# A decoder block on one core: low halves of the expert weights and the pair sums of local attention's second half formed by adding transfers, with the instruction streams reordered

### Which function is being tuned?

```python
x = x + local_attention(layernorm(x))     # windows of 10 and 20 tokens, 8 heads of 4 each
x = x + cross_attention(ctx[:1024 keys used, causal], layernorm(x), Wq)
x = x + experts(layernorm(x))

# local attention, per branch (window w), hd = 4
q, k, v = split((xw @ qkv_w + qkv_b).reshape(..., 3, heads, hd))
attn = einsum("bnqhd,bnkhd->bnhqk", q * hd ** -0.5, k) + bias      # a sum over hd = 4 products
out  = einsum("bnhqk,bnkhd->bnqhd", softmax(attn), v)

# experts: 8 of them and the shared one, HID = 256
h1 = gelu(einsum("td,edh->teh", flat, w1) + b1)
expert_out = einsum("teh,ehd->ted", h1, w2) + b2
mixed = einsum("ted,te->td", expert_out, top2_weights)
```

### What was edited?

- Low halves of w1 and w2: ScalarE writes -high into the low buffer (`w1_minus`, `w2_minus`), and two transfers for each weight, issued by GpSimd, add the weight to it (`w1_rest`, `w2_rest`). VectorE's six subtractions are gone. Waits for a whole low half now count 32 of the transfers' semaphore.
- Pair sums of half 1, both branches: a transfer issued by GpSimd adds elements 2, 3 onto elements 0, 1 (`second_pairs`). Half 0's stay on VectorE.
- The gates' loads share semaphores between the halves where they share a buffer.
- All engines get a new order: among others `xs_begin` goes from before the first product to after half 0's values, `window_product(1, 1)` ahead of half 0's second weighted product, `narrow` to the head of GpSimd's stream and `clear` behind `second_pairs(1)`; w2's high copy goes earlier.

```diff
+            def w1_minus():
+                act.wait_ge(w1_high_ready, 1)
+                act.activation(w1_lo[:], w1_hi[:].bitcast(F32), ACT.Copy, scale=-1.0).then_inc(minus_ready, 1)
+
+            def w2_minus():
+                act.wait_ge(w2_high_ready, 1)
+                act.wait_ge(wv_ps[0], HALVES)
+                act.activation(w2_lo[:], w2_hi[:].bitcast(F32), ACT.Copy, scale=-1.0).then_inc(minus_ready, 1)
...
+        CUTS = ((0, 5), (5, EX))
+        LOWS = 16 * len(CUTS)
...
+            def w1_rest():
+                pool.wait_ge(minus_ready, 1)
+                for a, z in CUTS:
+                    pool.dma_start(w1_lo[:, a:z].bitcast(F32), moe_w1_sb[:, a:z], accum_op=ALU.add).then_inc(w1_low_ready, 16)
+
+            def w2_rest():
+                pool.wait_ge(minus_ready, 2)
+                for a, z in CUTS:
+                    pool.dma_start(w2_lo[:, a:z].bitcast(F32), moe_w2_sb[:, a:z], accum_op=ALU.add).then_inc(w2_low_ready, 16)
+
+            def second_pairs(b):
+                pool.wait_ge(product_ready, 2 - b)
+                pool.dma_start(prod[b][1][:, 0:2, :], prod[b][1][:, 2:4, :], accum_op=ALU.add).then_inc(paired[b], 16)
+
             rstd0_pow(0)
-            clear()
             rstd0_pow(1)
             rstd1_pow(0)
             rstd1_pow(1)
+            narrow()
             xn_tiles()
+            w1_rest()
+            second_pairs(1)
+            clear()
+            second_pairs(0)
...
             rstd4_pow(3)
+            rstd2_pow(1, 0)
             xs_add(1, 0)
-            rstd2_pow(1, 0)
+            w2_rest()
             rstd3_pow(1, 0)
...
-            def w1_low(a):
-                dve.wait_ge(w1_high_ready, 1)
-                n = EX // W1_CUTS
-                e = slice(a * n, (a + 1) * n)
-                dve.tensor_tensor(w1_lo[:, e], moe_w1_sb[:, e], w1_hi[:, e].bitcast(F32),
-                                  ALU.subtract).then_inc(w1_low_ready, 1)
...
                 if (b, h) == (0, 1):
-                    dve.wait_ge(w1_low_ready, W1_CUTS)
+                    dve.wait_ge(w1_low_ready, LOWS)
...
-                    dve.wait_ge(w2_low_ready, W1_CUTS)
+                    dve.wait_ge(w2_low_ready, LOWS)
...
-            xs_begin()
             bias_low()
             window_product(1, 0)
-            window_pairs(1, 0)
+            window_pairs(1)
             window_product(0, 0)
-            w1_low(0)
-            window_pairs(0, 0)
+            window_pairs(0)
             window_scores(1, 0)
             window_scores(0, 0)
             window_weighted(1, 0)
+            value_add(1, 0)
+            window_product(1, 1)
             window_weighted(0, 0)
             value_add(0, 0)
-            value_add(1, 0)
-            window_product(1, 1)
+            window_values(1, 0)
             window_values(0, 0)
-            window_values(1, 0)
-            w1_low(1)
-            w1_low(2)
-            window_pairs(1, 1)
+            xs_begin()
             window_product(0, 1)
             xc_add(0)
-            window_pairs(0, 1)
             xp_add(0, 0)
...
-            w2_low(0)
             xf_low(0, 0)
+            xf_low(0, 1)
             router_logits(0)
-            xf_low(0, 1)
             xp_norm(1, 0)
             router(0)
-            w2_low(1)
-            w2_low(2)
+            x1_moments(1, 0)
             moe_low(0, 0, 0)
-            x1_moments(1, 0)
```

More of the change, by code:

```diff
@@ L257, in decoder_layer @@
         gates_stored = sem("gates_stored")
-        ld_gate = [[sem(f"ld_gate_{h}_{e}") for e in range(E)] for h in range(HALVES)]
+        ld_gate = [sem(f"ld_gate_{n}") for n in range(E + E // 2)]
         stored = sem("stored")
@@ L406, in gate, with gate_signal @@
             return gates_late[:, e - 1, :] if e <= E // 2 else gates[:, e - 1 - E // 2, :]
+        def gate_signal(h, e):
+            if h == 0:
+                return e - 1
+            return E + e - 1 if e <= E // 2 else e - 1 - E // 2
         def parts(h, e):
@@ L993, in _ @@
             softmax(7)
-            moe_gelu(0, 5, 0)
             moe_gelu(0, 5, 1)
+            moe_gelu(0, 6, 0)
+            moe_high(0, 4)
             pT_copy(7)
-            moe_high(0, 4)
+            moe_gelu(0, 6, 1)
             moe_high(0, 5)
-            moe_gelu(0, 6, 0)
-            moe_gelu(0, 6, 1)
-            xf_high(1, 0)
[L1002 to L1006, removed]
+            moe_gelu(0, 7, 0)
+            moe_high(0, 6)
+            xfT_copy(1, 0)
+            moe_gelu(0, 7, 1)
+            xfT_copy(1, 1)
+            gelu_table()
+            xf_high(1, 0)
+            xf_high(1, 1)
             moe_gelu(0, 8, 0)
-            xf_high(1, 1)
-            moe_gelu(0, 8, 1)
             router_exp(1)
             moe_high(0, 7)
+            moe_gelu(0, 8, 1)
             moe_gelu(1, 0, 0)
-            moe_high(0, 8)
             wT_copy(1)
             moe_gelu(1, 0, 1)
+            moe_high(0, 8)
             moe_gelu(1, 1, 0)
+            moe_high(1, 0)
             moe_gelu(1, 1, 1)
-            moe_high(1, 0)
             moe_gelu(1, 2, 0)
@@ L1138, in window_product, with window_pairs @@
                 if (b, h) == (0, 1):
[L1140 removed]
+                    dve.wait_ge(w1_low_ready, LOWS)
                 q = qkv[b][h][:, 0:HD]
                 k = qkv[b][h][:, HD:2 * HD]
[L1143 to L1146 removed]
+                product = dve.tensor_tensor(prod[b][h][:, 0:HD, :].rearrange(SHAPE, i=w, h=nh),
+                                            spread(q, 2, w), spread(k, 3, w), ALU.mult)
+                if h:
+                    product.then_inc(product_ready, 1)
+                else:
+                    step(product)
+            def window_pairs(b):
                 settle()
[L1149 removed]
+                dve.tensor_tensor(prod[b][0][:, 0:2, :], prod[b][0][:, 0:2, :], prod[b][0][:, 2:4, :],
                                   ALU.add).then_inc(qk_ready[b], 1)
@@ L1355, in moe_gate @@
                 q = (h * EX + e) * NC + z - 1
-                dve.wait_ge(ld_gate[h][e - 1], 16)
+                dve.wait_ge(ld_gate[gate_signal(h, e)], 32 if h and e > E // 2 else 16)
                 dve.wait_ge(moe_h_ready, q + 1)
@@ L1464, in _ @@
             moe_low(0, 1)
-            moe_gate(0, 2)
-            b2_low()
+            moe_low(0, 2)
             pT_copy(5)
@@ L1470, in _ @@
             moe_gate(0, 3)
+            x2_tile(5)
+            moe_gate(0, 4)
             x2_moments(4)
-            moe_gate(0, 4)
-            x2_tile(5)
+            x2_moments(5)
+            pT_copy(6)
+            row_max(7)
+            moe_low(0, 3)
             x2_norm(4)
[L1475 to L1479, removed]
             x2_tile(6)
+            x2_moments(6)
             pT_copy(7)
+            moe_gate(0, 5)
+            moe_low(0, 4)
+            moe_gate(0, 6)
             x2_norm(5)
-            x2_moments(6)
-            moe_gate(0, 5)
+            x2_tile(7)
             x2_norm(6)
-            moe_low(0, 4)
-            x2_tile(7)
             x2_moments(7)
-            moe_gate(0, 6)
             moe_low(0, 5)
             x2_norm(7)
+            moe_low(0, 6)
+            moe_gate(0, 7)
             xf_low(1, 0)
-            moe_gate(0, 7)
-            moe_low(0, 6)
+            router_logits(1)
             xf_low(1, 1)
-            moe_gate(0, 8)
-            router_logits(1)
             router(1)
             moe_low(0, 7)
+            moe_gate(0, 8)
             moe_low(0, 8)
@@ L1510, in _ @@
             moe_low(1, 4)
-            x3_tiles(0, 0, 4)
             moe_gate(1, 6)
+            moe_low(1, 5)
             moe_gate(1, 7)
-            moe_low(1, 5)
             moe_low(1, 6)
@@ L1517, in _ @@
             moe_low(1, 7)
+            moe_low(1, 8, 0)
             moe_gate(1, 8, 1)
-            moe_low(1, 8, 0)
+            x3_tiles(0, 0, 4)
             moe_low(1, 8, 1)
@@ L1649, in qk_sum @@
                 pe.wait_ge(half_ready, 1)
-                pe.wait_ge(qk_ready[b], h + 1)
+                if h:
+                    pe.wait_ge(paired[b], 16)
+                else:
+                    pe.wait_ge(qk_ready[b], 1)
                 src = prod[b][h][:, n, :]
@@ L1920, in _ @@
             xi_rows(0)
+            idle_first(4)
             xi_rows(1)
+            idle_first(1)
+            idle_first(1)
             idle_first(4)
             idle_narrow(1)
+            idle_first(1)
+            idle_first(1)
             idle_narrow(1)
-            idle_first(1)
+            idle_narrow(1)
             channels(1, 0)
-            idle_narrow(1)
+            query_centre()
             channels(0, 0)
-            idle_first(1)
             qkv_rows(1, 0, 0, 10)
             qkv_rows(1, 0, 10)
-            idle_first(4)
+            idle_first(1)
+            qkv_rows(0, 0, 0, 5)
+            channels(1, 1)
             channels(0, 1)
-            qkv_rows(0, 0, 0, 5)
             qkv_rows(0, 0, 5)
-            channels(1, 1)
-            idle_first(1)
+            proj_up()
```

(121 more changed lines are left out.)

83 lines of the change are left out of this document (38 added, 45 removed).

### What does the profiler show before the change?

The page is one execution under the profiler, slowest core; times in us unless marked ns, Lnnn a source line. Parts: engine busy times, 40 slices in busy tenths (PEclk is TensorE's granted clock), DMA queues, the critical chain, the costliest instruction groups (busy, mean ns, idle before and its releaser), DMA issues.

```text
span 168.0 us, 3149 instructions
## 1 busy us (share of the span) xinstructions
PE 154.1 (92%) x1116; PEld 116.7 (69%) x1121; DVE 140.6 (84%) x250; ACT 103.6 (62%) x186; POOL 50.8 (30%) x62
## 2 busy tenths in 40 slices
PE   0798999999999988899859999999999999999992
PEld 0745885478988457789736766777788778887861
DVE  3886699999897899997698668999888893999972
ACT  3113248323093571855959877995997699899641
POOL 7489999000000697302470030030514000000000
PEclk9999999999999999999995999999999999999999
DMA  5999100000000000000000038400000005821102
GB/s 141 365 292 413 49 4 0 2 4 4 0 0 0 0 6 0 0 0 4 0 0 2 2 93 244 171 0 0 2 4 0 0 0 139 269 102 31 31 0 62
DMA packets 5233, 10.23 MB, mean 61 GB/s; under 512 B 627, under 2 KB 2287, under 8 KB 4962
## 3 DMA queue, kind: packets, MB, share of 16 engines
q1 hardware_dynamic: 4902, 9.74, 18.0%
q10 hardware_dynamic: 316, 0.29, 0.6%
HBM read 9.47 MB, written 0.56 MB: 60 GB/s over the span
## 4 chain that ended last, share of the span: by engine, by line
PE 71%; DVE 16%; issue 4%; DMA 2%; ACT 2%; POOL 2%; POOLq 1%; DVEq 0%; ACTq 0%
PE ps L1530 64%; PE ps L1814 3%; DVE room L1173 2%; DMA x_sb<-in_x 2%; PE ps L1594 2%; DVE xf_lo L1297 2%; DVE room L1180 1%; DVE st L1076 1%; POOLq L94 1%; DVE room L1358 1%; POOL rstd L582 1%; POOL rstd L580 1%; DVE xcT L1210 1%; DVE room L1070 1%; PE ps L1738 1%
## 5 line engine op out<-in xcount | busy, mean ns | idle before, releaser
L1370 DVE TENSOR_TENSOR low<-room,high 128x1024 fp32r<-128x1024 f32 (+1 forms) x20 | 22.1, 1112 | 2.7 <-ACT high L902 2.5
L886 ACT ACTIVATE room<-ps,consts_sb 128x512 f32<-128x512 f32 x36 | 23.2, 682 | 1.6 <-PE ps L1530 1.0
L902 ACT ACTIVATE high<-room 128x1024 fp32r<-128x1024 f32 (+1 forms) x20 | 19.1, 969 | 3.8 <-DVE room L1358 3.1
L580 POOL TENSOR_SCALAR rstd<-mv 128x1 f32<-128x1 f32 (+4 forms) x13 | 5.5, 425 | 45.6 <-DVE mv L1281 31.1
L1530 PE MATMUL ps<-xf_hi,w_hi 128*128 128x512 f32 x36 | 16.5, 458 | 0.0
L1530 PE MATMUL ps<-xf_lo,w_hi 128*128 128x512 f32 x36 | 14.7, 408 | 1.7 <-DVE xf_lo L1297 1.7
L592 POOL TENSOR_SCALAR xn<-x_sb,mv,rstd 128x128 f32<-128x128 f32 x8 | 15.8, 1979 | 0.0
L1358 DVE TENSOR_TENSOR room<-room,gates 128x1024 f32<-128x1024 f32 (+1 forms) x13 | 14.7, 1136 | 0.7 <-ACT room L886 0.7
L582 POOL TENSOR_TENSOR rstd<-rstd,minus_half 128x1 f32<-128x1 f32 (+4 forms) x18 | 14.7, 817 | 1.9
L1530 PE MATMUL ps<-high,w_hi 128*128 128x512 f32 x36 | 14.6, 406 | 0.0
L1530 PE MATMUL ps<-xf_hi,w_lo 128*128 128x512 f32 x36 | 14.4, 399 | 0.0
(11 more groups left out here) (211 smaller groups left out, 373.5 us busy)
## 6 DMA issues: line engine op xcount, KB each, us to landing
gates<-gate_rows SPq DMA_DIRECT2D x12, 256.0 KB, 5.8
moe_w_sb<-in_moe_w SPq DMA_DIRECT2D x2, 1152.0 KB, 11.8
ffn_hids<-gate_rows SPq DMA_DIRECT2D x4, 256.0 KB, 4.0
pr<-in_ctx SPq DMA_DIRECT2D x1, 576.0 KB, 6.3
out<-acc SPq DMA_DIRECT2D x8, 64.0 KB, 1.6
ffn_hids<-in_bias SPq DMA_DIRECT2D x1, 434.7 KB
late_sb<-in_late SPq DMA_DIRECT2D x1, 404.0 KB, 11.0
x_sb<-in_x SPq DMA_DIRECT2D x1, 320.0 KB, 3.8
```

Of the source, the lines that this page charges most:

```text
L580: step(pool.tensor_scalar(dst, src, scale, eps, ALU.mult, ALU.add))
L886: act.activation(hidden_at(q), ps[:, z_bank(q), :], ACT.Gelu, bias=cols_sb[:, i:i + 1]).then_inc(moe_h_ready, 1)
L902: act.activation(split_part(high, h, e, a, z), hidden_part(h, e, a, z), ACT.Copy).then_inc(high_ready, 1)
L1370: dve.tensor_tensor(split_part(low, h, e, a, z), hidden_part(h, e, a, z), split_part(high, h, e, a, z).bitcast(F32), ALU.subtract).then_in ...
```

### How long did it take before?

| what | value |
|---|---|
| time, median of 2 runs | 174.41 us (173.78 to 175.05) |
| the profiled execution: its own time, its span | 169.81 us, 168.0 us |
| busy over the span: TensorE, VectorE, ScalarE, GpSimd | 92%, 84%, 62%, 30% |
| VectorE busy in 20-30, 30-40 us | 9.93, 9.91 of 10 us |
| VectorE busy in 50-60, 60-70, 70-80 us | 8.25, 9.71, 8.62 of 10 us |
| TensorE busy in each 10 us from 100 to 160 us | 9.83 to 10.00 us, VectorE 8.29 to 9.96 |
| TensorE's multiplications of zeros in the span | 38, 13.0 us |
| GpSimd: the 8 `xn` tiles, then idle | 15.8 us from 13.87 us, idle 26.24 us until 55.86 us |
| ScalarE: one pass over a weight of 128x2304 | 2.11 us (w1), 2.15 us (w2) |
| granted TensorE clock, mean | 0.988 |

### Faster or slower?

The edit cost 2.6% of the run time.

The change makes the kernel slower: 176.91 us (median of 11 runs, 175.02 to 179.72) against 171.63 us for the kernel before (10 runs, 171.18 to 175.05), a ratio of 1.0257 with a 95% interval of 1.0212 to 1.0302.

The account below looks back on a forecast made before the run. VectorE was taken to bound the kernel until about 66 us, TensorE from 90 us. Gains of 4 us (of 5.5) and 1 us from w2, less 1 us given back, made 174.4 - 4 = 170.4 us; predicted 170.5, between 167.0 and 175.0.

Parts of the forecast that it names:

- The 174.4 us that it started from: Time of the kernel before that the forecast subtracted its 4 us gain from, 174.4 - 4 = 170.4 us.
- VectorE sets the pace, so 4 of 5.5 us are gained: Until about 66 us VectorE limits; taking w1's low half and half 1's pair sums off it gains 4 of 5.5 us.
- The chain of waits: Until about 66 us it names TensorE; set aside for VectorE because TensorE hides its waits behind multiplications of zeros.
- The transfers' sizes: Adding transfers take 8 to 12 us for a weight, 5 to 8 us for the larger pair sum; mostly hidden, barely.
- the forecast 35 us: w1's transfer can start when the xn tiles are done, at about 35 us, and lands at 43 to 47 us.
- The rival that I named: Adding transfers at half rate: w1's lands past 55 us, VectorE stalls 8 us or more, 178 us; slower by over 2%: 0.13.
- A wait in order for w2's transfer: At the first moe_low, which waits in order for w2's transfer: 1 us given back.
- the 0.95 us of w2's low half at 84.64 us: Only this piece of w2's low half stands on the path, ahead of the low part TensorE waits 1.69 us for; 1 us gained.

### Why was the prediction wrong?

It said 170.5 us, 4 us under the kernel before, within 167 to 175 us, and gave slower a chance of 0.13. Measured were 176.91 us against 171.63 us, ratio 1.0257 (1.0212 to 1.0302). The 174.4 us that it started from were the median of two executions; ten gave 171.63 us. So 2.8 us of the forecast gain stood in the base, and the change itself, forecast as 4 us gained, lost 5.3 us.

**The main cause: the new orders.** With VectorE doing its old work in the new orders, and no adding transfer at all, the kernel took 178.68 us (177.83 to 179.24), ratio 1.0573 (1.0484 to 1.0663); with the transfers in the old orders it took 173.66 us, ratio 1.0172 (0.9993 to 1.0351), the kernel before beside both 171.21 us. So the new orders alone cost the whole loss, 7.5 us between the medians; the transfers in the old orders bring no gain, and a loss of theirs isn't shown. Whether they give back a part in the new orders (176.91 against 178.68 us, measured at different times, with ranges that overlap) isn't shown either. The new orders on all engines were known before the prediction, and its sum has no term for them: they were put at nothing without a reason. This is the step that failed most.

Where the orders lose can be read from the traces, at marks on VectorE. To the first score maximum of half 0 the changed kernel and the one with the new orders alone need 32.5 and 32.6 us, the kernel before 28.9 us and the changed kernel with its early orders put back on four engines 27.3 us. From half 1's scores to its sum of branches every kernel with the old orders of that part takes 26.1 us, also beside the transfers, and every one with the new orders 27.3 to 28.7 us: VectorE puts a moment of half 0 ahead of half 1's value sum and waits 2.21 us there, while TensorE waits 1.92 us for a gelu of ScalarE. From half 1's x1 to the end it is 70.8 to 71.2 us with the old late orders and 72.2 to 72.3 us with the new; which of the exchanged instructions makes this 1.1 us wasn't tried.

**TensorE's clock has a part in it; how large a part isn't shown.** In the changed kernel the granted clock was at the lower level, 1.2 GHz, from about 17 to 31 us, where the kernel before had 1.00 throughout. The same matmuls of half 0's pair sums show it, changed kernel first, then the kernel before (timeline of TensorE):

```profile
27.75 2.87 PE L1553 MATMUL ps<-prod,half_ident 128*128 128x400 f32 x4
```

```profile
25.57 1.52 PE L1530 MATMUL ps<-prod,half_ident 128*128 128x400 f32 x4
```

Four matmuls took 2.87 us instead of 1.52 us. In that stretch VectorE waits 4.11 us for a copy of ScalarE, a single wait that looked like the first to mend; with this one copy moved back the product started 4.0 us earlier, and the score maximum behind it no earlier at all (32.94 against 32.52 us), since TensorE's slow matmuls ended the stretch. The clock was 1.00 from 16 to 17 us and 0.59 from 17 to 18 us. Before it fell TensorE had multiplied zeros (11 in 2.54 us from 10.55 us), then transposed, waited 0.25 us, and done 160 small matmuls of 33 rows by 24 columns in 2.69 us from 14.66 us; its waits of 0.47 and 0.84 us end at 17.82 and 19.59 us, as the clock fell and after it. In all six kernels with VectorE's new early order, also in the one that had TensorE's and ScalarE's old early orders, the first long fall began between 17 and 22 us; with 12 more multiplications of zeros it came at 20 us, though TensorE was busy 10.00 of 10 us from 10 to 20 us. What exactly makes it fall there stays open; also the kernel with only its late orders new, whose early orders are the old ones, had a short fall at 22 to 26 us in the profiled execution. The Trainium skill says in "TensorE: Matmul & The Clock Gate", section "What's actually happening", that the throttled state is the default and that a monitor of TensorE's activity sets the clock. The traces agree with the first half of that: the first multiplications of zeros take 0.48 us each in the kernel before (7 in 3.39 us from 9.32 us) and in the changed one (4 in 1.91 us from 7.84 us), and 0.23 us each a little later in the changed one.

**"VectorE sets the pace, so 4 of 5.5 us are gained": wrong.** I took a VectorE that is busy 9.41 of 10 us from 40 to 50 us for the limit. With 5.5 us of its work left out, and no transfer in its place, the kernel took 168.49 us at a clock of 0.989, where the kernel before takes 168.0 to 169.8 us, and 172.82 us at 0.970, where the kernel before takes 171.2 to 172.8 us: nothing gained. 3.6 of the 5.5 us stood between 46.1 and 49.6 us, in the shadow of a chain: half 0's normalized values, ScalarE's ox copies, TensorE's sums, ScalarE's ot copies, the projection, the xcT copy. The timeline of VectorE before shows it, as I could have read it:

```profile
49.55 1.81 DVE L1143 TENSOR_TENSOR moe_w_sb<-qkv 128x1600 f32<-128x1600 f32 x1
52.54 1.28 DVE L1210 TENSOR_TENSOR xcT<-ps,xcT 128x156 f32<-128x156 f32 x4 [1.18 <-ACT xcT L775]
```

After all of that work VectorE still waits 1.18 us for ScalarE. Another 0.98 us, the smaller pair sum, wasn't in the full stretch (from 50 to 60 us VectorE is busy 8.25 of 10 us); it stood between this xcT sum and the next sum that TensorE feeds, and those two start 2.08 us apart with the pair sum (52.54 and 54.62 us) and without it (51.05 and 53.13 us). The first piece, 0.94 us at 27.02 us, was as free: with everything left out half 0's first score maximum came 1.2 us earlier and the end of the profiled execution 1.3 us (166.7 against 168.0 us), but VectorE's first product had come 1.5 us earlier already (18.12 against 19.66 us), ahead of all that was left out. From that product to the score maximum it is 9.55 us without the piece and 9.22 us with it, as VectorE then waits 1.26 us for TensorE. The chain of waits, which I set aside because TensorE hides its waits behind zeros, named TensorE and ScalarE for 45 to 55 us, and from 47.73 to 54 us with real work.

**The transfers' sizes: right.** I estimated 8 to 12 us for a weight and 5 to 8 us for the larger pair sum; w1's two transfers were issued from 37.8 us and landed after 5.4 and 7.2 us, together 8.0 us from the first issue to the second landing, the pair sums after 5.9 and 3.9 us. The start came near the forecast 35 us, but not when the xn tiles were done: they end at 26.7 us, and GpSimd then waits 11.1 us for ScalarE, which writes the negative high half from 35.3 us, in its order behind an exponential for which it had waited 6.8 us for VectorE's scores. In the changed kernel no wait of VectorE or TensorE names a transfer. The rival that I named, transfers at half the rate, didn't come about. A wait in order for w2's transfer, priced at 1 us, came only with the transfers in the old orders, where VectorE's first low part of an expert waited 3.6 us for it and the chain of waits ran through the transfer; that stage took 14.4 us at full clock, the kernel before 14.9 us with a fall of the clock in it, so its price can't be told. Whether the 0.95 us of w2's low half at 84.64 us were on the path can't be told from these runs, since the clock falls at other places in this stage.

**What stays open**: how the loss of 5 us at the median divides between orders and clock. The stage costs are of one execution each, and they are not additive: with the early orders put back the first stage gained 5.2 us in the trace, but the median, 174.84 us, was only 2.1 us under the changed kernel's. At one and the same clock, 0.988, this kernel took 173.27 us against 168.0 to 169.8 us, so about 4 us lie in the orders behind 55 us and in the transfers together, by a single execution. With the orders of 55 to 85 us put back as well one execution took 169.90 us at 0.985, so most of these 4 us would lie in those orders, again by one execution. Whether the transfers have a part in the clock's late falls stays open too: from half 1's sum of the two branches to its first x1 the new orders alone took 13.9 us with no fall, and every kernel that had the transfers beside the new late orders took 14.3 to 16.0 us with a fall between 94 and 104 us; the transfers in the old orders had none there.

### What carries over to other kernels?

Before work is taken off a busy engine, look at the first wait behind it: if the engine waits there for another one, the work stood in the shadow of a chain and its removal gives nothing until that chain is shorter; leaving the work out, and comparing executions at the same clock, tells it. A new order on all engines is a change of its own, with a price of its own, and has to be measured apart from the work that it is meant for. A wait's length isn't its worth: 4.1 us of waiting went away with one line moved, and the chain ended where it had.

### What did the runs show of the hardware?

- At the start the listed clock was 1.00 while a multiplication of zeros took 0.48 us, and 0.23 us a few microseconds later: there the duration tells more than the list.
- The clock divides executions of one kernel: the kernel before took 168.0 to 169.8 us at a mean of 0.988 or 0.989 and 171.2 to 172.8 us at 0.967 to 0.970; not all follows the mean, as four executions took 174.9 to 175.5 us at 0.974 and 0.980. A busy TensorE didn't hold the clock: in the kernel with more multiplications of zeros it was busy 10.00 of 10 us from 10 to 20 us, and the clock was 0.50 from 20 to 30 us.
- An adding transfer within SBUF wasn't slower than this kernel's load of the same weight from DRAM (1152 KB in 11.6 us, others beside it): the pieces of 640 and 512 KB, two together, landed 5.3 and 7.2 us after their issue in the changed kernel (w1's, with the transfers in the old orders, 5.8 and 8.6 us), and 175 GB/s of moved data are listed for 40 to 50 us in the changed kernel at a DMA share of 0.90. ScalarE's pass that writes the negative took 2.1 us ahead of it, and GpSimd 0.9 to 1.2 us for each issue. The Trainium skill has the rule that sends such a transfer to GpSimd ("DMA: Bandwidth & Descriptors", section "SWDGE vs HWDGE vs iDMA": accumulating is done from GpSimd only). Here all of them were issued from GpSimd and run in the queue that is listed as software_dynamic; no run tried another engine.
